# Low-rank FFN: the second product taken from the gelu's fp32 output, one gelu a chunk, chunks in fours on alternating halves of the output partitions

### What does this kernel compute?

```python
P = jnp.einsum('bsd,dr->bsr', x, U1)                       # D 256 -> R 64
H = jax.nn.gelu(jnp.einsum('bsr,rf->bsf', P, V1) + b1)     # 64 -> F 1024
Q = jnp.einsum('bsf,fr->bsr', H, U2)                       # 1024 -> 64
return jnp.einsum('bsr,rd->bsd', Q, V2) + b2               # 64 -> 256
...
x = x + jnp.tanh(g_ffn[1]) * _L1_ffn_ref(_layernorm(x, axis=-1), ...)
```

### Which lines change?

The gelu is computed once a chunk, to fp32, and kept for all eight chunks. U2 stays in fp32, 64 columns wide, and `u2` is one fp32 product a chunk: even chunks add up in output partitions 0 to 63, odd ones in 64 to 127. The following product with V2, whose rows are held twice, adds the two halves as it added the products of the high and low part before. The splitting of the gelu's output is gone. `v1`, the gelus and `u2` are issued four chunks at a time, four ahead, and the other steps are placed between the fours.

```diff
-        U2s = view(region_a, f_o + 3328, [FC, R2], F16)
+        U2s = view(region_a, f_o + 3328, [FC, R])
-        fh = view(region_a, 0, [4, GN])
-        fhh = view(region_a, 4 * GN, [FC, 2, GN], F16)
+        fh = view(region_a, 0, [FC, GN])
-        LEAD = 3
+        LEAD = 4
...
+        def ahead(g, f, nxt):
+            if f + LEAD < FC:
+                return [(g, f + LEAD + k) for k in range(LEAD)]
+            return [(g + 1, f + LEAD - FC + k) for k in range(LEAD)] if nxt else []
...
                     act.wait_ge(s_fv1, FC * g + f + 1)
-                    if f not in HI_ON_VECTOR:
-                        wait(act, s_fu2, FC * (g - 1) + f + 1)
-                        nc.scalar.activation(fhh[:, f, 0, :], src, ACT.Gelu_apprx_tanh, ...).then_inc(s_fhi, 1)
-                    wait(act, s_flo, FC * g + f - 3)
-                    nc.scalar.activation(fh[:, f % 4, :], src, ACT.Gelu_apprx_tanh, ...).then_inc(s_fge, 1)
+                    wait(act, s_fu2, FC * (g - 1) + (f + 1))
+                    nc.scalar.activation(fh[:, f, :], src, ACT.Gelu_apprx_tanh, ...).then_inc(s_fge, 1)
                 def body(g, par, prev, nxt, nxt2):      # ScalarE
+                    for f in range(0, FC, LEAD):
+                        if nxt and f == 0:
+                            x_hi(g + 1, 1)
+                        for at in ahead(g, f, nxt):
+                            gelu(*at)
+                        if nxt and f == 0:
+                            rank_hi(g + 1)
+                        if nxt2 and f == LEAD:
+                            x_hi(g + 2, 0)
...
-                def h_lo(g, f):                          # VectorE: cast in chunks 3 and 7, subtraction in all
-                    ...
+                def body(g, par, prev, nxt, nxt2):      # VectorE; with prev and nxt:
+                    q_hi(g - 1, 1 - par); x_lo(g + 1, 1); q_lo(g - 1, 1 - par); rank_lo(g + 1)
+                    residual(g - 1, 0); xn(g + 2, 0, 3); residual(g - 1, 1); xn(g + 2, 1, 3); x_lo(g + 2, 0)
...
                 def u2(g, par, f):                       # TensorE
-                    pe.wait_ge(s_flo, FC * g + f + 1)
+                    pe.wait_ge(s_fge, FC * g + (f + LEAD))
                     if f == 0:
                         wait(pe, s_fql, g - 1)
-                    for part in range(2):
-                        last = nc.tensor.matmul(banks[:, Q_BANKS[par], :], U2s[:, f, :], fhh[:, f, part, :],
-                                                start=(f == 0 and part == 0), stop=(f == FC - 1 and part == 1))
-                    last.then_inc(s_fu2, 1)
+                    for k in range(LEAD):
+                        half = slice(k % 2 * R, k % 2 * R + R)
+                        last = nc.tensor.matmul(banks[half, Q_BANKS[par], :], U2s[:, f + k, :], fh[:, f + k, :],
+                                                start=(f == 0 and k < 2), stop=(f + k >= FC - 2))
+                    last.then_inc(s_fu2, LEAD)
...
                 def body(g, par, prev, nxt, nxt2):      # TensorE
+                    for f in range(0, FC, LEAD):
+                        if nxt and f == 0:
+                            tx(g + 1, 1)
+                        if prev and f == LEAD:
+                            v2(g - 1, 1, 2 * (g + 2) if nxt else 2 * NG)
+                        for at in ahead(g, f, nxt):
+                            v1(*at)
+                        if nxt and f == 0:
+                            u1(g + 1)
+                        if prev and f == 0:
+                            v2(g - 1, 0, 2 * (g + 2) if nxt else 2 * NG)
+                        if nxt2 and f == LEAD:
+                            tx(g + 2, 0)
                         u2(g, par, f)
```

More of the change, by code:

```diff
@@ L1612, in flamingo_kernel @@
         V1_BANKS = (1, 3, 4, 6)
-        HI_ON_VECTOR = (3, 7)
-        LEAD = 3
-        TX1_AT, U1_AT, TX0_AT, Q_AT, V2_AT = 1, 3, 7, 2, (3, 5)
-        XN_AT = (4, 6)
+        LEAD = 4
         s_fl = sem("ffn_loaded")
@@ L1635, in flamingo_kernel @@
         s_fge = sem("ffn_gelu")
-        s_fhi = sem("ffn_h_hi")
-        s_fhv = sem("ffn_h_hi_by_vector")
-        s_flo = sem("ffn_h_lo")
         s_fu2 = sem("ffn_u2")
@@ L1721, in weights @@
                     nc.scalar.activation(V2s[:, 0], V2r, ACT.Copy, scale=AS).then_inc(s_fw, 1)
-                    nc.scalar.activation(U2s[:, :, 0:R], U2r, ACT.Copy, scale=AS).then_inc(s_fw, 1)
+                    nc.scalar.activation(U2s, U2r, ACT.Copy, scale=AS).then_inc(s_fw, 1)
                     nc.scalar.activation(fbias16, fbias, ACT.Copy, scale=AS).then_inc(s_fw, 1)
@@ L1743, in gelu @@
                     act.wait_ge(s_fv1, FC * g + f + 1)
-                    if f not in HI_ON_VECTOR:
-                        wait(act, s_fu2, FC * (g - 1) + f + 1)
-                        nc.scalar.activation(fhh[:, f, 0, :], src, ACT.Gelu_apprx_tanh, bias=fb1[:, f:f + 1],
-                                             scale=1.0 / (AS * AS)).then_inc(s_fhi, 1)
-                    wait(act, s_flo, FC * g + f - 3)
-                    nc.scalar.activation(fh[:, f % 4, :], src, ACT.Gelu_apprx_tanh, bias=fb1[:, f:f + 1],
+                    wait(act, s_fu2, FC * (g - 1) + (f + 1))
+                    nc.scalar.activation(fh[:, f, :], src, ACT.Gelu_apprx_tanh, bias=fb1[:, f:f + 1],
                                          scale=1.0 / (AS * AS)).then_inc(s_fge, 1)
                 def body(g, par, prev, nxt, nxt2):
[L1753 to L1757, removed]
+                    for f in range(0, FC, LEAD):
[4 more added lines that the diff above has]
+                        if nxt and f == 0:
                             rank_hi(g + 1)
+                        if nxt2 and f == LEAD:
+                            x_hi(g + 2, 0)
                 def rest():
@@ L1794, in rank_lo, with q_hi @@
                     nc.vector.tensor_tensor(hi_rows, banks[R:R2, 2, :], hi_rows, ALU.subtract).then_inc(s_fsl, 1)
-                def h_lo(g, f):
[L1797 to L1809, removed]
+                def q_hi(g, par):
                     dve.wait_ge(s_fu2, FC * (g + 1))
@@ L1812, in q_split, with q_lo @@
                     nc.vector.tensor_copy(fq[:, 0, :], banks[:, Q_BANKS[par], :]).then_inc(s_fqh, 1)
+                def q_lo(g, par):
                     dve.wait_ge(s_fqh, g + 1)
@@ L1821, in body @@
                 def body(g, par, prev, nxt, nxt2):
[L1822 to L1835, removed]
+                    if prev:
+                        q_hi(g - 1, 1 - par)
+                    if nxt:
+                        x_lo(g + 1, 1)
+                    if prev:
+                        q_lo(g - 1, 1 - par)
+                    if nxt:
+                        rank_lo(g + 1)
+                    if prev:
+                        residual(g - 1, 0)
+                    else:
+                        stats(4)
+                        stats(5)
+                    if nxt2:
+                        xn(g + 2, 0, 3 if prev else 2)
+                    if prev:
+                        residual(g - 1, 1)
+                    if nxt2:
+                        xn(g + 2, 1, 3 if prev else 2)
+                        x_lo(g + 2, 0)
+                    if not prev:
+                        stats(6)
+                        stats(7)
                 def weights():
@@ L1838, in weights @@
                     for lo, r, hi in ((U1s[:, 1], U1r, U1s[:, 0]), (V1s[:, 1], V1r, V1s[:, 0]),
-                                      (V2s[:, 1], V2r, V2s[:, 0]), (U2s[:, :, R:R2], U2r, U2s[:, :, 0:R])):
+                                      (V2s[:, 1], V2r, V2s[:, 0])):
                         nc.vector.scalar_tensor_tensor(out=lo, in0=r, scalar=AS, in1=hi, op0=ALU.mult,
@@ L1862, in rest @@
                     stats(3)
-                    for f in range(LEAD):
-                        h_lo(0, f)
                     x_lo(1, 0)
                     group_loop(dve, body)
-                    q_split(NG - 1, 1)
+                    q_hi(NG - 1, 1)
+                    q_lo(NG - 1, 1)
                     for pair in range(2):
@@ L1928, in body @@
                 def body(g, par, prev, nxt, nxt2):
[L1929 to L1933, removed]
+                    for f in range(0, FC, LEAD):
[6 more added lines that the diff above has]
+                        if nxt and f == 0:
                             u1(g + 1)
-                        if prev and f in V2_AT:
-                            v2(g - 1, V2_AT.index(f), 2 * (g + 2) if nxt else 2 * NG)
+                        if prev and f == 0:
+                            v2(g - 1, 0, 2 * (g + 2) if nxt else 2 * NG)
+                        if nxt2 and f == LEAD:
+                            tx(g + 2, 0)
                         u2(g, par, f)
@@ L1946, in first_rank @@
                 def first_rank():
-                    pe.wait_ge(s_fwl, 6)
+                    pe.wait_ge(s_fwl, 5)
                     pe.wait_ge(attention1["exp_done"], H * T)
```

### What did one profiled run look like?

One profiled execution on the slowest core, in us unless ns is written; L12 is line 12 of the kernel. 1 busy time (PEld: TensorE's weight loads), 2 busy tenths in 40 slices (PEclk: granted clock), 3 DMA queues, 4 the chain that ended last, 5 costly groups with the idle time before them and its releaser, 6 DMA issues. The chain is left out here.

```text
span 1242.5 us, 28912 instructions
## 1 busy us (share of the span) xinstructions
PE 1127.6 (91%) x8636; PEld 894.8 (72%) x8637; DVE 865.1 (70%) x1721; ACT 700.0 (56%) x2303; POOL 553.0 (45%) x637
## 2 busy tenths in 40 slices
PE   6699999968769999999999999986999999976997
PEld 4478888845458888888888887883777777753443
DVE  4799999966836645555455553456788888867996
ACT  2499999925234433333333332346788888755774
POOL 4677777755032222222222221046899999630100
PEclk9799999979779999999999999998999999989999
DMA  5250000035333342222222333021111111000112
GB/s 175 73 174 27 1 1 1 1 112 195 102 94 87 91 106 75 73 76 74 74 76 76 76 76 104 19 72 34 31 31 34 35 34 35 9 1 1 35 34 68
DMA packets 93529, 77.50 MB, mean 62 GB/s; under 512 B 49108, under 2 KB 84048, under 8 KB 93329
## 3 DMA queue, kind: packets, MB, share of 16 engines
q1 hardware_dynamic: 86641, 57.93, 16.0%
q0 software_dynamic: 6816, 18.62, 5.5%
HBM read 47.69 MB, written 18.61 MB: 53 GB/s over the span
## 5 line engine op out<-in xcount | busy, mean ns | idle before, releaser
L1337 ACT ACTIVATE work<-banks,b_cols 128x256 f32<-128x256 f32 x312 | 130.8, 470 | 275.5 <-PE banks L1270 274.7
L578 ACT ACTIVATE work<-banks,nmax 128x77 f32<-128x77 f32 x1024 | 272.0, 384 | 0.6 <-issue 0.2
L697 PE MATMUL banks<-region_b,work 128*128 128x256 f16 x1920 | 222.4, 274 | 3.3 <-DVE x_res L513 3.3
L1289 PE MATMUL banks<-region_b,work 128*128 x1872 | 223.5, 273 | 0.0
L697 PEld LDWEIGHTS banks<-region_b,work 128*128 128x128 f16 x1920 | 189.0, 98 | 26.1 <-DVE work L501 2.9
L1353 DVE CAST work<-work 128x512 f16<-128x512 f32 x156 | 71.8, 460 | 183.7 <-ACT work L1337 183.4
L1289 PEld LDWEIGHTS banks<-region_b,work 128*128 128x128 f16 x1872 | 181.5, 98 | 23.4 <-issue 0.2
L631 POOL TENSOR_TENSOR work<-work,srec 128x1232 f32<-128x1232 f32 x64 | 143.8, 2247 | 41.1 <-DVE srec L530 24.5
L478 DVE TENSOR_REDUCE smax<-banks 128x6 f32<-128x462 f32 (+1 forms) x192 | 108.8, 579 | 45.9 <-PE banks L662 43.7
L1245 POOL COPY idx_ring<-slot_token 128x2 int32<-128x2 int32 x39 | 8.3, 213 | 295.8 <-issue 239.1
L578 ACT ACTIVATION_READ_ACCUMULATOR work<-banks,nmax 128x1 f32 x512 | 132.2, 259 | 0.0
(11 more groups left out here) (228 smaller groups left out, 1796.6 us busy)
## 6 DMA issues: line engine op xcount, KB each, us to landing
ys<-work SPq DMA_DIRECT2D x39, 256.0 KB, 2.3
region_a<-in_L_ffn_W SPq DMA_DIRECT2D x31, 256.0 KB, 2.8
region_b<-in_L_ffn_W SPq DMA_DIRECT2D x7, 1024.0 KB, 8.0
x_res<-in_x SPq DMA_DIRECT2D x4, 1024.0 KB, 11.2
xs<-region_b SPq DMA_DIRECT2D x8, 512.0 KB, 3.5
out<-x_res SPq DMA_DIRECT2D x8, 512.0 KB, 2.9
wkv_early<-in_L_xattn_w_kv SPq DMA_DIRECT2D x6, 256.0 KB, 3.8
work<-xs,idx_ring POOLq DMA_INDIRECT x78, 3.2
```

The costliest lines, as they stand in the source:

```text
L578: nc.scalar.activation(S[:, par, h * SK:(h + 1) * SK], pS[:, b, at:at + SK], ACT.Exp, bias=nmax[:, par, h:h + 1], scale=softmax_scale, **s ...
L697: last = nc.tensor.matmul(pO, PT[:, par, pp, j, :], VW[:, pv, b2, j, :], start=(n == 0), stop=(n == 3 * J - 1))
L1289: last = nc.tensor.matmul(pY[:, s, :], hh[:, b, ph, k, s * P:(s + 1) * P], wB[:, bass.ds(e, 1), o:o + D].rearrange("p a m -> p (a m)"), st ...
L1337: nc.scalar.activation(hf[:, b % 2, k * TT:(k + 1) * TT], banks[:, b, k * TT:(k + 1) * TT], ACT.Gelu, bias=b1f[:, bass.ds(e * FC + (2 * b ...
```

### How long did it take before?

| | |
|---|---|
| Time, median of three runs | 1244.98 us (1244.01 to 1248.98) |
| The profiled execution | 1244.24 us, span 1242.5 us |
| TensorE (PE) busy | 1127.6 us, 91% |
| VectorE (DVE) busy | 865.1 us, 70% |
| ScalarE (ACT) busy | 700.0 us, 56% |
| GpSimd (POOL) busy | 553.0 us, 45% |
| Granted TensorE clock, mean | 0.961 of full speed |

### Faster or slower?

The kernel now needs 0.73% less time.

The kernel takes 1237.80 us (median of eight runs, 1233.85 to 1242.12), against 1246.51 us for the kernel before on the same chip: a ratio of 0.9927 with a 95% interval of 0.9909 to 0.9945, so about 9 us faster. The forecast was 1233 us, in a range of 1223 to 1256 us.

The account below looks back on a forecast made before the run. VectorE was taken to bound the FFN before, TensorE after. Savings of 3 to 4 us over five steady groups, about 5 in the first two and 3 to 4 in the tail made about 12 us: 1233 us, range 1223 to 1256.

Parts of the forecast that it names:

- Which engine sets the pace: Low-rank FFN: VectorE, busy 11.96 of 12.60 us, sets the pace before; relieved of over 6 us a group, TensorE limits.
- Do two half-width fp32 products overlap?: FFN's second product on TensorE: eight fp32 products take about 3.7 us a group side by side, 7.2 us one after another.
- products that do not overlap: Strongest opposite case, FFN: group 14.6 us or more, five groups lose 11 us, kernel 1254 us; called a real chance.
- The group's time: Steady FFN group: 11.1 us of TensorE work plus about 0.7 us stall, 11.8 us; five groups save 3 to 4 us.
- a stall of 0.7 us: Steady FFN group: a transpose's copy queues behind four gelus, adding about 0.7 us to TensorE's 11.1 us.
- The start: First two FFN groups, where VectorE also does the statistics: about 5 us saved.
- The tail: End of the FFN: one short pass over four chunks instead of the gelu pairs saves 3 to 4 us.

### Why was the prediction right, and where it was off?

**The main cause.** The kernel became 9 us faster (1246.5 to 1237.8 us) because VectorE, which set the pace of the low-rank FFN, lost the splitting of the gelu's output, while TensorE's work hardly grew. From the side of the kernel before: with the subtraction on 256 of 512 columns and nothing else touched (the low parts of the other columns are left out) it took 1238.98 us (ratio 0.9934), and a steady group fell from 12.38 to 11.86 us, 0.52 of the 0.74 us that the whole change brought. From the side of the kernel after: with all the removed VectorE work put back, on data that nothing waits for, it took 1244.05 us, a group 12.10 us in place of 11.64. With that work 7.6 of the 10.0 us gained in the profiles of the FFN came back, and by the times about 5 of 9 us. Of the 2.4 us left in the profiles about 1.7 us are a matter of the clock, told under the tail; whether the rest is the new order or the missing wait for that work was not taken apart.

**Which engine sets the pace.** The forecast named VectorE before the change and TensorE after it. Both held, though the busy times before, 11.96 us of VectorE and 11.69 of TensorE in 12.60 us, are too close to tell by themselves. What tells is who waits: in three steady groups of the kernel before TensorE waited for VectorE 2.7 us (us in total, times, longest us; L1879 is the transposes, L1889 the U1 product, L1818 VectorE's residual, L1789 its low part of the transposed tiles):

```profile
PE banks L1879 <- DVE x_res L1818: 1.3, 3, 0.5
PE banks L1879 <- DVE region_a L1789: 1.1, 3, 0.5
PE banks L1889 <- DVE region_a L1789: 0.3, 2, 0.2
```

It never waited there for the subtraction itself: what the subtraction held up was the other work behind it in VectorE's program. Now TensorE is busy 11.43 of 11.62 us and waits for VectorE 0.6 us in four groups. This is also why about 6 us less of VectorE's work a group brought only 0.74 us a group: all beyond TensorE's 11.4 us cannot be collected.

**Do two half-width fp32 products overlap?** For the eight fp32 products with U2, each on 64 output columns, the forecast took 3.7 us a group if two on different halves of the output partitions run side by side and 7.2 us if not, and could find nothing in the trace for either. They do: four take 1.94 us on alternating halves and 3.65 us on one half, a factor of 1.88. With four on one half the kernel took 1258.78 us, and the forecast's figure for products that do not overlap had been 1254 us. That figure lay inside the stated range, so the kernel's time alone would have settled little: the run on one half is what shows the overlap. The Trainium skill, "TensorE: Matmul & The Clock Gate", Part 3, has matmuls on distinct column groups run concurrently, with 2.38 times for three of 32 columns; this case's timeline agrees in kind, with 1.88 times for two of 64.

**The group's time.** The forecast was 11.8 us, as 11.1 us of TensorE's work and a stall of 0.7 us, in which a transpose waits because ScalarE's copy queues behind four gelus; measured were 11.64 us, as 11.43 us and about 0.2 us. The stall's mechanism was right, for the chain runs from the four gelus through ScalarE's copy and VectorE's low part to the next transposes, but its size was under a third of mine, since TensorE's own work reached almost as far. With three more gelus beside each four, it grew to 2.0 us and the kernel took 1258.34 us. The two errors, 0.3 us too little for TensorE and 0.5 us too much for the stall, partly cancelled, and that was luck.

**The start.** The start is the first two groups, up to the U1 products of the third, where VectorE also makes the statistics of the layer norm. Here the term was mis-sized: 5 us forecast, 3.6 us measured. I had not counted what of VectorE's work stays on the path there, as the chain of the kernel after shows (L1757 is the statistics, L1774 the low part that the U1 product L1872 waits for):

```profile
...
1141.16 1.42 DVE region_a L1757 x4
1142.98 1.30 DVE region_a L1757 x4
...
1147.37 1.32 DVE region_a L1757 x4
1149.09 1.30 DVE region_a L1757 x4
...
1151.36 0.61 DVE region_a L1774
1152.02 1.47 PE banks L1872 x6
...
```

Four sets of statistics stand in VectorE's program ahead of that low part. The busy times of start and tail (PE, PEld, DVE, ACT, POOL, then the mean granted clock), of the kernel before and then of the kernel after, give VectorE 24.16 of 26.18 us before and 14.24 of 22.61 us now, on a path that goes through it all the same:

```profile
...
1127.87:1154.05 26.18, 17.02 (x75) 7.80 (x76) 24.16 (x68) 17.67 (x30) 4.46 (x2) 0.93 0.00 0
...
1215.95:1242.50 26.55, 18.27 (x98) 9.57 (x96) 17.22 (x27) 11.17 (x19) 0.00 (x0) 0.93 0.18 60
...
```

```profile
...
1129.41:1152.02 22.61, 16.17 (x71) 6.93 (x71) 14.24 (x52) 12.62 (x21) 1.07 (x2) 0.92 0.00 0
1210.22:1234.00 23.78, 17.95 (x102) 8.25 (x100) 8.18 (x12) 6.64 (x12) 0.00 (x0) 0.99 0.20 67
...
```

The clock does not disturb this comparison: in both starts TensorE ran on the chain at a granted clock of 0.50 for about 3.5 us, which cost 1.4 us before and 1.6 us now.

**The tail.** The tail runs from the U1 products of the last group to the end; 3 to 4 us were forecast, for shorter queues of gelus, and 2.8 us measured. Only about 1.1 us of these belong to the work and its waits. In the kernel before TensorE waited 1.98 us for VectorE behind the last gelus, and then ran at a granted clock of 0.50, 1.2 GHz in place of 2.4, for some 3.3 us of the chain; the kernel after has no such wait, and its clock stayed at 1.00 while TensorE worked. What the half clock cost is seen by the same passes at full clock in the run with half of the subtraction (L1909 is the U2 passes, L1899 the V1 passes):

```profile
...
1229.81 0.85 PE banks L1909 x2
1230.67 0.85 PE banks L1899 x2
...
```

```profile
...
1224.43 0.43 PE banks L1909 x2
1224.86 0.43 PE banks L1899 x2
...
```

From the end of that wait to the same point in the chain, six U2 passes in a row, it took 4.89 us there and 3.22 us here, 1.7 us apart. The run with half of the subtraction had TensorE idle for some 1.7 us at the same place and kept its clock, so it is not shown that the fall of the clock, and with it these 1.7 us, belongs to the change. The forecast had no term for it.

Start and tail together are what puts 12 us forecast against 10.0 us in the profiles of the FFN and 9 us by the ratio.

**Why the fours.** The forecast priced the order by fours only as a stall, and did not say that the overlap needs it. It is as vital as the halves: the same products and the same single gelu, chunk by chunk in the old order, took 1265.00 us, since two full-width V1 passes stand between any two half-width ones and each change of width costs about 0.1 us more.

### What carries over to other kernels?

Taking work off the busiest engine pays down to the next engine's sum and no further: read both sums in the same stretch before you price it. An fp32 product with 64 output columns stood in here for two fp16 passes on split data at nearly the same TensorE time (0.47 us against 0.43 us), but only with neighbours in the program that write different halves of the output partitions and nothing of full width between them. Grouping for that puts the in-order engines' small steps behind bursts, so an engine that is half idle can come onto the path.

### What did the runs show of the hardware?

- Four fp32 products of 128x64 by 512 columns took 1.94 us on alternating output halves and 3.65 us on one half. In both, each of the eight records had its own weight load.
- A change of width has a price. On the chain, alternating one half-width fp32 product with two full-width fp16 passes, the first took 1.00 us (0.90 us in a burst) and the two passes 0.54 us (0.43 us among their like), which over eight chunks is about 1.7 us a group. It goes with the width rather than with the type: in the run with four on one half, the fp32 transposes of full width took 0.59 us behind a burst of fp32 products and 0.44 us behind fp16 passes, and a V2 pass 0.22 us behind a burst and 0.11 us elsewhere. The Trainium skill, "TensorEngine Tiling (Array Packing)", Key Properties, says that changing the tiling mode drains TensorE; the chain agrees in that each change costs time, these 0.1 us.
- That price closes the sum. An estimate from the chain: four products on one half took 3.58 us and one alone 1.00 us, so a product is 0.86 us and going to half width 0.14 us; going back is 0.11 us. The old order has eight stretches of half-width products a group in place of two, six more at 0.25 us, 1.5 us; measured were 16.24 us against 14.78 us. By the same two figures four products on alternating halves come to twice 0.86 and 0.14, 1.86 us, where the chain has 1.87 us: the two halves overlap nearly in full.
- TensorE's granted clock fell to 0.50 (1.2 GHz in place of 2.4) for some 3.3 to 3.6 us at a time behind some idle stretches of TensorE and not behind others: in the tail behind 1.98 us in the kernel before, and not behind 1.72 us in the run with half of the subtraction. A pair of fp16 passes took 0.85 us there and 0.43 us at full clock.
